# Normalising queries and keys before the rotation: norms by one power instruction on GpSimd, and the rotation's sum made by accumulating transposes

## The diff under test

- ScalarE no longer copies q and k to SBUF and no longer makes the first guess of the inverse root. It squares into rows of 17 columns, the last of which holds 1e-6, so that the head sums have the epsilon in them.
- VectorE loses the Newton step. It gains `qk_normalised`, 128x512, which reads PSUM and multiplies by the inverse root; it stands where the second Newton instruction did. The sine part is made from the normalised values, one place before the predicated copies.
- GpSimd computes the inverse root with one `pow` over 128x32 and the cosine part. It no longer adds the two parts or normalises. Its list has another order.
- TensorE transposes the cosine part and the sine part into the same PSUM columns, the second one accumulating: eight instructions in place of four. The next tile's product waits for `qk_normalised` instead of the copy and the squares.

```diff
--- before.py
+++ after.py
@@ -113,11 +97,10 @@
         xn = sb("xn", [P, RING, D])
         hT_hi, hT_lo = sb("hT_hi", [P, RING, C, P], F32R), sb("hT_lo", [P, RING, C, P], F32R)
         v_seq = sb("v_seq", [P, RING, H, S, HD])
-        sq = sb("sq", [P, 2 * D])
-        qk, q_cos = sb("qk", [P, RING, 2 * D]), sb("q_cos", [P, RING, 2 * D])
-        q_sin, q_rot, qk_n = (sb(n, [P, 2 * D]) for n in ("q_sin", "q_rot", "qk_n"))
-        ss, ss_ln, ss_rs0, ss_nt, ss_nu, ss_rs = (sb(n, [P, RING, 2 * H]) for n in
-                                                  ("ss", "ss_ln", "ss_rs0", "ss_nt", "ss_nu", "ss_rs"))
+        sq = sb("sq", [P, 2 * H, HD + 1])
+        qk_n, q_cos, q_sin = (sb(n, [P, RING, 2 * D]) for n in ("qk_n", "q_cos", "q_sin"))
+        ss, ss_rs = sb("ss", [P, RING, 2 * H]), sb("ss_rs", [P, RING, 2 * H])
+        inv_sqrt = sb("inv_sqrt", [P, 2 * H])
         kT = sb("kT", [P, C, P])
         q_mask = sb("q_mask", [P, C, A, P])
         e = sb("e", [P, RING, G, C, A * T])
@@ -155,10 +138,7 @@
             sem(name) for name in ("h_bn_ok", "h_mv_ok", "h_ln_ok", "h_rs0_ok", "h_nt_ok", "h_nu_ok", "h_rs_ok"))
         xn_ok, hT_mm, hT_hi_ok, hT_lo_ok = sem("xn_ok"), sem("hT_mm"), sem("hT_hi_ok"), sem("hT_lo_ok")
         v_mm, v_ok, qk_mm, sq_ok = sem("v_mm"), sem("v_ok"), sem("qk_mm"), sem("sq_ok")
-        qk_ok, cos_ok, sin_ok, rot_ok = sem("qk_ok"), sem("cos_ok"), sem("sin_ok"), sem("rot_ok")
-        ss_ok, ss_ln_ok = sem("ss_ok"), sem("ss_ln_ok")
-        ss_rs0_ok, ss_nt_ok, ss_nu_ok, ss_rs_ok = (
-            sem(name) for name in ("ss_rs0_ok", "ss_nt_ok", "ss_nu_ok", "ss_rs_ok"))
+        cos_ok, sin_ok, ss_ok, ss_rs_ok = sem("cos_ok"), sem("sin_ok"), sem("ss_ok"), sem("ss_rs_ok")
         qk_n_ok, qkT_mm, qkT_ok = sem("qk_n_ok"), sem("qkT_mm"), sem("qkT_ok")
         scores_mm, e_ok = sem("scores_mm"), sem("e_ok")
         den_mm, av_mm, den_ln_ok, den_r0_ok, den_t_ok, den_s_ok = (
@@ -238,7 +218,10 @@
             pool.wait_ge(zeroed, 1)
             nc.gpsimd.affine_select(out=ident[:], in_=ident[:], compare_op=ALU.not_equal, fill=1.0, base=0,
                                     pattern=[[-1, P]], channel_multiplier=1).then_inc(ident_ok, 1)
+            nc.gpsimd.memset(sq[:, :, HD:HD + 1], QK_EPS).then_inc(zeroed, 1)
+            nc.gpsimd.memset(inv_sqrt[:], -0.5).then_inc(zeroed, 1)
             nc.gpsimd.memset(v_seq[:], 0.0).then_inc(zeroed, 1)
+            pool.wait_ge(zeroed, 4)
 
             def pool_frames(n, m):
 
@@ -260,31 +243,22 @@
                 pool.wait_ge(h_ok, n + 1)
                 nc.gpsimd.tensor_tensor(h_bo[:, m % RING], h[:, m % RING], bo_rows[:], ALU.add).then_inc(h_bo_ok, 1)
 
+            def qk_scale(n, m):
+
+                if m >= RING:
+                    pool.wait_ge(qk_n_ok, n - RING + 1)
+                pool.wait_ge(ss_ok, n + 1)
+                nc.gpsimd.tensor_tensor(ss_rs[:, m % RING], ss[:, m % RING], inv_sqrt[:], ALU.pow).then_inc(ss_rs_ok, 1)
+
             def rope_cosine(n, m):
 
-                pool.wait_ge(qk_ok, n + 1)
+                if m >= RING:
+                    pool.wait_ge(qkT_mm, n - RING + 1)
+                pool.wait_ge(qk_n_ok, n + 1)
                 nc.gpsimd.tensor_tensor(
                     q_cos[:, m % RING].rearrange("p (h d) -> p h d", d=HD),
-                    qk[:, m % RING].rearrange("p (h d) -> p h d", d=HD),
+                    qk_n[:, m % RING].rearrange("p (h d) -> p h d", d=HD),
                     rope_cos.unsqueeze(1).to_broadcast([P, 2 * H, HD]), ALU.mult).then_inc(cos_ok, 1)
-
-            def rotated(n, m):
-
-                if m >= 1:
-                    pool.wait_ge(qk_n_ok, n)
-                pool.wait_ge(sin_ok, n + 1)
-                pool.wait_ge(cos_ok, n + 1)
-                nc.gpsimd.tensor_tensor(q_rot[:], q_cos[:, m % RING], q_sin[:], ALU.add).then_inc(rot_ok, 1)
-
-            def normalised(n, m):
-
-                if m >= 1:
-                    pool.wait_ge(qkT_mm, n)
-                pool.wait_ge(ss_rs_ok, n + 1)
-                pool.wait_ge(rot_ok, n + 1)
-                nc.gpsimd.tensor_tensor(
-                    qk_n[:].rearrange("p (h d) -> p h d", d=HD), q_rot[:].rearrange("p (h d) -> p h d", d=HD),
-                    ss_rs[:, m % RING].unsqueeze(2).to_broadcast([P, 2 * H, HD]), ALU.mult).then_inc(qk_n_ok, 1)
 
             def attn_low(n, m):
 
@@ -302,13 +276,12 @@
                 nc.gpsimd.tensor_tensor(h1_bf[:, m % RING], h1[:, m % RING], bf_rows[:], ALU.add).then_inc(h1_bf_ok, 1)
 
             def order(at):
+                at(-2, residual1)
+                at(1, rope_cosine)
+                at(-1, attn_low)
+                at(0, residual)
                 at(5, pool_frames)
-                at(-2, residual1)
-                at(0, residual)
-                at(1, rope_cosine)
-                at(1, rotated)
-                at(1, normalised)
-                at(-1, attn_low)
+                at(2, qk_scale)
 
             run(pool, order)
 
@@ -368,12 +341,6 @@
             def g_guess(n, m):
                 exp_of_ln(g_ln[:, m % RING], g_rs0[:, m % RING], -0.5, g_ln_ok, g_rs0_ok, n)
 
-            def ss_guess_ln(n, m):
-                ln(ss[:, m % RING], QK_EPS_COL, ss_ln[:, m % RING], ss_ok, ss_ln_ok, n)
-
-            def ss_guess(n, m):
-                exp_of_ln(ss_ln[:, m % RING], ss_rs0[:, m % RING], -0.5, ss_ln_ok, ss_rs0_ok, n)
-
             def den_guess_ln(n, m):
                 act.wait_ge(den_mm, n + 1)
                 nc.scalar.activation(den_ln[:, m % RING], bank_den[:, 0:D], ACT.Ln).then_inc(den_ln_ok, 1)
@@ -412,13 +379,13 @@
                 act.wait_ge(scores_mm, n + 1)
                 if m >= RING:
                     act.wait_ge(av_mm, n - RING + 1)
-                nc.scalar.activation(e[:, m % RING], ps_scores[:], ACT.Exp, scale=HD ** -0.5 / 4).then_inc(e_ok, 1)
+                nc.scalar.activation(e[:, m % RING], ps_scores[:], ACT.Exp, scale=HD ** -0.5).then_inc(e_ok, 1)
 
             def values(n, m):
 
                 act.wait_ge(v_mm, n + 1)
                 if m == 0:
-                    act.wait_ge(zeroed, 2)
+                    act.wait_ge(zeroed, 4)
                 if m >= RING:
                     act.wait_ge(av_mm, n - RING + 1)
                 for q in range(S):
@@ -431,14 +398,9 @@
                 act.wait_ge(qk_mm, n + 1)
                 if m >= 1:
                     act.wait_ge(ss_ok, n)
-                nc.scalar.activation(sq[:], ps_qk, ACT.Square).then_inc(sq_ok, 1)
-
-            def qk_copied(n, m):
-                act.wait_ge(qk_mm, n + 1)
-                if m >= RING:
-                    act.wait_ge(cos_ok, n - RING + 1)
-                    act.wait_ge(sin_ok, n - RING + 1)
-                nc.scalar.activation(qk[:, m % RING], ps_qk, ACT.Copy).then_inc(qk_ok, 1)
+                if m == 0:
+                    act.wait_ge(zeroed, 4)
+                nc.scalar.activation(sq[:, :, 0:HD], ps_qk.rearrange("p (h d) -> p h d", d=HD), ACT.Square).then_inc(sq_ok, 1)
 
             def mixing_high(n, m):
                 if m == 0:
@@ -457,10 +419,7 @@
                 at(-1, g_guess)
                 at(2, squares)
                 at(3, hT_high)
-                at(2, qk_copied)
-                at(2, ss_guess_ln)
                 at(5, pT_high)
-                at(2, ss_guess)
                 at(-1, h1T_high)
                 at(3, values)
                 at(1, exps)
@@ -555,22 +514,6 @@
 
             def g_scaled(n, m):
                 scaled(h1[:, m % RING], g_mv[:, m % RING], g_rs[:, m % RING], xn1[:, m % RING], g_rs_ok, xn1_ok, n)
-
-            def ss_newton_a(n, m):
-
-                dve.wait_ge(ss_rs0_ok, n + 1)
-                nc.vector.tensor_tensor(ss_nt[:, m % RING], ss_rs0[:, m % RING], ss_rs0[:, m % RING],
-                                        ALU.mult).then_inc(ss_nt_ok, 1)
-
-            def ss_newton_b(n, m):
-                dve.wait_ge(ss_nt_ok, n + 1)
-                nc.vector.scalar_tensor_tensor(ss_nu[:, m % RING], ss[:, m % RING], QK_EPS, ss_nt[:, m % RING],
-                                               ALU.add, ALU.mult).then_inc(ss_nu_ok, 1)
-
-            def ss_newton_c(n, m):
-                dve.wait_ge(ss_nu_ok, n + 1)
-                nc.vector.scalar_tensor_tensor(ss_rs[:, m % RING], ss_nu[:, m % RING], 3.0, ss_rs0[:, m % RING],
-                                               ALU.subtract, ALU.mult).then_inc(ss_rs_ok, 1)
 
             def mixed(n, m):
 
@@ -622,24 +565,32 @@
             def pT_low(n, m):
                 low(ps_pT, pT_hi[:, m % RING], pT_lo[:, m % RING], pT_hi_ok, n, pT_lo_ok)
 
+            def qk_normalised(n, m):
+
+                dve.wait_ge(ss_rs_ok, n + 1)
+                if m >= RING:
+                    dve.wait_ge(cos_ok, n - RING + 1)
+                nc.vector.tensor_tensor(
+                    qk_n[:, m % RING].rearrange("p (h d) -> p h d", d=HD), ps_qk.rearrange("p (h d) -> p h d", d=HD),
```

(35 more changed lines are left out.)

## The program it belongs to

```python
q = apply_rope(q)                       # rot1 = x1 * cos - x2 * sin, rot2 = x1 * sin + x2 * cos
k = apply_rope(k)
q = q / jnp.sqrt(jnp.sum(q * q, axis=-1, keepdims=True) + 1e-06)
k = k / jnp.sqrt(jnp.sum(k * k, axis=-1, keepdims=True) + 1e-06)
attn = jnp.einsum('bthd,bshd->bhts', q, k) / math.sqrt(HD)
attn = jax.nn.softmax(attn, axis=-1)
out = jnp.einsum('bhts,bshd->bthd', attn, v).reshape(b, t, d)
return out @ Wo + bo
```

## Where the time went without the edit

| | before |
|---|---|
| time, median of 3 runs | 431.91 us (431.02 to 432.49) |
| span of the profiled execution, first to last instruction | 431.6 us |
| busy: TensorE, weight load, VectorE | 318.6, 229.2, 361.7 us (84% for VectorE) |
| busy: ScalarE, GpSimd | 262.5, 252.2 us |
| mean granted TensorE clock | 0.911 of full |

### Its profile

One profiled execution on the slowest core, in us unless ns is written; L12 is line 12 of the kernel. 1 busy time (PEld: TensorE's weight loads), 2 busy tenths in 40 slices (PEclk: granted clock), 3 DMA queues, 4 the chain that ended last, 5 costly groups with the idle time before them and its releaser, 6 DMA issues.

```text
span 431.6 us, 9515 instructions
## 1 busy us (share of the span) xinstructions
PE 318.6 (74%) x3106; PEld 229.2 (53%) x3106; DVE 361.7 (84%) x999; ACT 262.5 (61%) x709; POOL 252.2 (58%) x263
## 2 busy tenths in 40 slices
PE   1487978777777888887777777888877777787753
PEld 0245755555455666665555454666654555554442
DVE  2336679999999999999999999999999999996652
ACT  3124676767667766666767667766666767575430
POOL 4706556666666667666666666667666664554410
PEclk9997988999999888889999999888899999898665
DMA  7910100111111111101111111111111100000000
GB/s 259 356 50 0 51 2 12 51 63 61 63 63 62 61 61 61 56 30 46 50 61 61 61 61 61 61 61 61 53 33 47 53 12 14 14 14 13 14 12 24
DMA packets 11398, 24.25 MB, mean 56 GB/s; under 512 B 1324, under 2 KB 6766, under 8 KB 11374
## 3 DMA queue, kind: packets, MB, share of 16 engines
q1 hardware_dynamic: 10032, 22.29, 14.8%
q10 hardware_dynamic: 1342, 1.66, 1.2%
HBM read 19.75 MB, written 4.19 MB: 55 GB/s over the span
## 4 chain that ended last, share of the span: by engine, by line
DVE 45%; PE 28%; issue 12%; POOL 6%; ACT 3%; DMA 3%; ACTq 1%; POOLq 0%; DVEq 0%
PE bank_out L725 11%; DVE xn L504 9%; PE bank_h L725 5%; DVE q_sin L633 5%; DVE ss L641 4%; DVE o_f L611 3%; POOL o_lo L294 3%; DVE ss_nu L567 3%; DMA dft_sb<-dft 3%; DVE h L539 3%; DVE g_bn L482 2%; POOL qk_n L285 2%; PE bank_scores L731 2%; DVE den_s L590 2%; DVE o_swap L605 2%
## 5 line engine op out<-in xcount | busy, mean ns | idle before, releaser
L266 POOL TENSOR_TENSOR q_cos<-qk,const 128x512 f32<-128x512 f32 x32 | 40.7, 1272 | 66.8 <-ACT qk L441 66.8
L277 POOL TENSOR_TENSOR q_rot<-q_cos,q_sin 128x512 f32<-128x512 f32 x32 | 41.0, 1281 | 29.7 <-DVE q_sin L633 29.7
L731 PE MATMUL bank_out<-ident,xn 128*128 128x128 f32 x64 | 16.0, 337 | 46.3 <-DVE xn L504 46.3
L389 ACT ACTIVATE q_mask<-bank_scores,const 128x256 f32<-128x256 f32 x128 | 50.0, 480 | 0.0
L285 POOL TENSOR_TENSOR qk_n<-q_rot,ss_rs 128x512 f32<-128x512 f32 x32 | 35.4, 1108 | 19.1 <-DVE ss_rs L572 19.1
L246 POOL TENSOR_TENSOR pair_sum<-x_in 128x512 f32<-128x512 f32 x32 | 42.3, 1322 | 7.2 <-DMA x_in<-x 7.2
L611 DVE COPY_PREDICATED o_f<-const,o_swap 128x128 f32<-128x128 uint32 x64 | 42.2, 708 | 1.2
L346 ACT ACTIVATE h1T_hi<-bank_out 128x256 fp32r<-128x256 f32 x32 | 12.4, 386 | 47.3 <-PE bank_out L731 47.3
L294 POOL TENSOR_TENSOR o_lo<-o_f,o_hi 128x256 fp32r<-128x256 f32 x32 | 23.3, 729 | 30.1 <-ACT o_hi L346 30.1
L731 PEld LDWEIGHTS bank_out<-ident,xn 128*128 128x128 f32 x64 | 7.1, 156 | 60.9 <-DVE xn L504 60.9
L504 DVE TENSOR_SCALAR xn<-h,g_mv,g_rs 128x256 f32<-128x256 f32 x32 | 37.3, 1166 | 0.1
(11 more groups left out here) (106 smaller groups left out, 1135.0 us busy)
## 6 DMA issues: line engine op xcount, KB each, us to landing
x_in<-x SPq DMA_DIRECT2D x32, 512.0 KB, 3.3
out<-y SPq DMA_DIRECT2D x32, 128.0 KB, 1.7
w_raw<-w_qkv SPq DMA_DIRECT2D x1, 768.0 KB, 6.5
dft_sb<-dft ACTq DMA_DIRECT2D x1, 768.0 KB, 14.2
w_raw<-w_tok SPq DMA_DIRECT2D x1, 256.0 KB, 4.3
w_raw<-w_o SPq DMA_DIRECT2D x1, 256.0 KB, 9.8
w_freq<-w_re ACTq DMA_DIRECT2D x1, 256.0 KB, 11.0
w_freq<-w_im ACTq DMA_DIRECT2D x1, 256.0 KB, 12.2
```

What stands on the lines that cost most here:

```text
L266: nc.gpsimd.tensor_tensor(q_cos[:, m % RING].rearrange("p (h d) -> p h d", d=HD), qk[:, m % RING].rearrange("p (h d) -> p h d", d=HD), rop ...
L277: nc.gpsimd.tensor_tensor(q_rot[:], q_cos[:, m % RING], q_sin[:], ALU.add).then_inc(rot_ok, 1)
L389: last = nc.scalar.activation(q_mask[:, :, a, :], ps_qkT[:, 0:C, :], ACT.Copy, scale=head_mask[:, a:a + 1])
L731: mm = nc.tensor.transpose(ps[:, c, :], src[:, c * P:(c + 1) * P], ident[:])
```

## On the chip

Slower: a run takes 46.6% more time than it did.

The changed kernel takes 633.6 us (median of 4 runs, 632.4 to 633.8) against 432.2 us before in the same comparison: ratio 1.466, 95% interval 1.463 to 1.470. It is 201 us slower, 6.3 us for each of the 32 tiles.

The account below looks back on a forecast made before the run. VectorE's 9.2 us of an 11.7 us step was taken to bound the kernel; 0.25 us less work plus 0.1 us less contention, 0.35 us x 32 = 11 us off 431.9, gave 420.5 us, 8 in 10 between 406 and 440.

Parts of the forecast that it names:

- The price of the pow: On GpSimd, one pow over 128x32 replaces other work; no profile row prices it, taken as 0.7 us.
- My case for a slower time: Pow at 2 us over its assumed price holds up xn and the normalisation: 450 us in all; slower at 0.24.
- How the pow would do harm: VectorE's xn held up and the normalisation waiting: 0.6 us a step net of savings, at 2 us over price.
- A step changes by what changes inside VectorE's 9.2 us: Waits stay on VectorE from residual add to predicated copies; the 2.5 us through o_hi, o_lo and projection follow.
- The net work of VectorE: On VectorE's path, three Newton instructions removed, 0.9 us, normalisation out of PSUM added, 0.65 us: net 0.25 us less.
- Forecast for contention: VectorE beside GpSimd: xn gains about 0.4 us, copies up to 0.4, q_sin loses about 0.7; net 0.1 us less.
- The four more transposes are free: On TensorE ahead of the projection, 0.5 us more falls in the gap waiting for o_lo: free, barely.

## Afterwards

### Why the prediction was wrong

The forecast was 420.5 us, with a range to 440, and 633.6 was measured. **The loss has two causes of similar size, and both lengthen one ring of waits. The first is the pow over 128x32 on GpSimd, 5.44 us each. With logarithm and exponential in its place the kernel took 517.0 us, 117 less. The second is GpSimd's new list order, which puts a residual sum and the pooling of a later tile behind o_lo, the low part of the attention output that the projection needs. With those two jobs one tile ahead and the pow kept, the kernel took 545.5 us, 88 less. With both undone it took 414.8 us, 219 less, and 17 less than before.**

Point by point:

- **The price of the pow (wrong, the first step that failed).** No instruction of the profile before had that operation, and I took 0.7 us. My case for a slower time allowed 2 us over it. It took 5.44 us, over 20 times a multiplication of the same shape (0.25 us). Nothing in that profile bounded it, so the range should have.
- **How the pow would do harm (half wrong).** I expected it to hold up VectorE's layer-norm scaling xn, and the normalisation to wait for it, 0.6 us a step in all for 2 us over my price. In the changed kernel xn starts 0.2 us after the pow and takes 0.41 us, as without any GpSimd instruction beside it. The wait at the normalisation, which needs the pow's result, came: 3.3 us a step. The swap and the copies of the attention output stand behind it in VectorE's list, so the wait goes round the whole ring.
- **"A step changes by what changes inside VectorE's 9.2 us" (wrong, the second step that failed).** The forecast took the stretch of the chain that lies on VectorE and left the other 2.5 us, o_hi, o_lo and the projection, as they were. This holds only as long as the rest of the ring stays as it is. I had read the new list but asked only whether the rotation's jobs came in time. The list now runs the residual sum h_bo and the two pooling additions pair_sum and pooled (2.75 us) between o_lo and what TensorE waits for, because TensorE transposes pooled ahead of the projection and the query/key product. VectorE too waits for h_bo, 1.4 us a step, as the embedding may not overwrite its buffer before. In the kernel before with nothing but this order the time was 545.2 us, 113 more, with the same instructions.
- **TensorE's clock (left out).** The granted clock was 1.00 from 200 to 212 us before, and 0.53 in the changed kernel's query/key product (302.0 to 304.5 us). The six matmuls took 2.55 us of the ring there; between 216.99 and 218.55 us before, at a granted clock of 1.00, 1.56 us. The lower level is half the upper (1.2 and 2.4 GHz), and 0.53 is almost all of it at the lower. In the changed kernel the clock is 1.00 from 306.7 to 310.5 us. TensorE then does nothing until 314.3 us, while it waits for the sine part, and the transposes behind that wait (314.3 to 316.0) show 0.59. After another wait, for pooled (2.8 us a step), projection and product run at 0.51 (318.7 to 321.5), and from 321.5 us it is 1.00 again. With the projection (1.28 us for 0.97) the lower clock costs 1.3 us a step, or 42 of the 201 us, by an estimate from these single steps. It is part of the price of both causes, as it goes with their waits. It was not tried alone, and the waits are not shown to be all that sets it: the kernel before has steps with parts at the lower level too (0.86 on average from 150 to 198 us).
- **The net work of VectorE (right in direction, too small in size).** Forecast: 0.9 us of Newton step less, 0.65 us of normalisation more (measured 0.68 to 0.69). Forecast for contention: xn 0.4 us less, the copies up to 0.4 less, the sine part 0.7 more. Measured in a step with both causes undone: xn 0.40 us where it took 1.27, the two copies 0.50 us where they took 1.37, the sine part 1.73 where it took 0.75. So VectorE's busy time fell by about 1.0 us a step (11.1 to 10.1), not by 0.35. The step itself fell by 0.4 us (11.8 to 11.4), since VectorE now stands idle for 1.2 us a step instead of 0.7; the new part is a wait of 0.6 us at h1T_lo, in the mixing layer. That the forecast's 0.35 us lies near this 0.4 is luck. That the time of that kernel fell by 17.5 us (432.3 to 414.8) does not confirm the forecast of 11 us either: it has no pow at all. Its gain is not the clock's: from 200 to 247 us the kernel before has a granted clock of 1.00, and its steps take 11.7 to 11.8 us there as well. (The forecast's own terms give 0.35 x 32 = 11.2 us and so 420.7 us, not 420.5.)
- **The four more transposes are free (not shown alone).** The kernel without the pow and the late order has them and is 3.9% faster, so they do not undo its gain; they were not undone alone.

TensorE: the granted clock as the profile shows it after and before (window, then busy time of TensorE, weight load, VectorE, ScalarE, GpSimd with counts, granted clock, DMA share, GB/s). First the kernel after:

```profile
302.00:304.50 2.50, 2.50 (x10) 1.48 (x13) 2.29 (x10) 0.50 (x2) 0.00 (x0) 0.53 0.00 0
```

and the kernel before:

```profile
200.00:212.00 12.00, 8.94 (x98) 6.21 (x97) 11.41 (x33) 8.03 (x23) 8.03 (x9) 1.00 0.16 55
```

### What to carry to other kernels

An operation that no row of the profile prices is an unknown of its own: measure it first, or let the range span a factor of ten (here it was a factor of 8). Where engines run lists in order, the place of a job counts as much as its length: when a list is reordered, follow every job that now stands behind a late wait to its readers on other engines. A job whose operands are ready early belongs ahead of such a wait, or one tile ahead. And a change that comes out slow may contain a gain: here what remains without the pow and the late order made the kernel 3.9% faster.

### What the runs showed of the hardware

- pow on GpSimd, 128x32 fp32: 5.44 us, the same to 10 ns in 32 instances, against 0.25 us for a multiplication. That is (5.44 - 0.25) / 32 = 0.16 us more for each column of 128. Whether it grows with the columns was not tried. In the kernel before with the pow put right behind q_cos most instances are recorded with 5.62 us. The Trainium skill, GPSIMD Engine Reference, section "Elementwise — side-by-side cycle accounting", gives about 2.6 cycles for an element of a two-input elementwise instruction, in an example at 1.2 GHz, and has no figure for a power. At that clock it makes 2.2 ns a column, an estimate by that page. For sums and products the trace agrees: from 128x256 to 128x512 a GpSimd instruction goes from 0.72 to 1.26 us, 2.1 ns a column. For the pow it does not hold.
- The pow did not hold VectorE up. The stretch of the kernel after (timeline: start us, duration us, engine, line, operation):

```profile
303.25 0.42 DVE L463 TENSOR_SCALAR xn<-h,h_mv,h_rs 128x256 f32<-128x256 f32 x1
...
306.05 5.44 POOL L251 TENSOR_TENSOR ss_rs<-ss,inv_sqrt 128x32 f32<-128x32 f32 x1 [6.10 <-DVE ss L593]
306.27 0.41 DVE L463 TENSOR_SCALAR xn<-h,g_mv,g_rs 128x256 f32<-128x256 f32 x1
...
312.29 1.26 POOL L258 TENSOR_TENSOR q_cos<-qk_n,const 128x512 f32<-128x512 f32 x1
312.47 1.70 DVE L585 TENSOR_TENSOR q_sin<-qk_n,const 128x256 f32<-128x256 f32 x2
```

  The xn under the pow (0.41 us) is as short as the xn with GpSimd idle (0.42); beside q_cos, in the kernel before, it took 1.27. q_sin under q_cos takes 1.70 us for both halves where it took 0.75 before: its second half starts at 313.76, after q_cos has ended. In the kernel before with the pow alone, the second half of q_sin, which reads two inputs from SBUF, took 0.47 us within the pow, and the two copies 0.51 us, where they took 1.37 beside qk_n. The Trainium skill, SBUF — State Buffer, section "SBUF: two separate sides", says that GpSimd shares a pair of ports with those VectorE instructions that have two inputs in SBUF or run in a two-port mode, as an "exclusive lock" that the first keeps "for the whole instruction". For q_cos the trace agrees, for the pow it does not: the measurement decides, and the length of a GpSimd instruction alone does not tell how long VectorE is held up.
